# The dense columns of the first top layer: multiplied early and added by VectorE, or multiplied at the end with the rest

**Profiler page.** The page is one execution under the profiler, slowest core; times in us unless marked ns, Lnnn a source line. Parts: engine busy times, 40 slices in busy tenths (PEclk is TensorE's granted clock), DMA queues, the critical chain, the costliest instruction groups (busy, mean ns, idle before and its releaser), DMA issues.

```text
span 634.6 us, 7697 instructions
## 1 busy us (share of the span) xinstructions
PE 607.1 (96%) x1956; PEld 367.8 (58%) x1956; DVE 561.0 (88%) x511; ACT 296.7 (47%) x343; POOL 445.7 (70%) x310
## 2 busy tenths in 40 slices
PE   4489899999999999999999999999999999999998
PEld 1135446566666666566666656666666656566553
DVE  0459897999999999999999999999999999989882
ACT  2223454545364454545374554546463544534333
POOL 5768684878888796978888787978888763802120
PEclk9989999999999999999999999999999999999999
DMA  7699979896979697896979697887979795947500
GB/s 237 145 227 245 239 196 245 199 233 160 248 160 241 159 248 207 205 251 158 238 169 251 155 257 179 222 235 169 241 163 248 165 249 152 225 107 194 136 1 0
DMA packets 100937, 123.15 MB, mean 194 GB/s; under 512 B 41453, under 2 KB 44514, under 8 KB 100666
## 3 DMA queue, kind: packets, MB, share of 16 engines
q1 hardware_dynamic: 95802, 121.69, 76.2%
q0 software_dynamic: 5120, 1.29, 1.8%
HBM read 119.95 MB, written 2.98 MB: 194 GB/s over the span
## 4 chain that ended last, share of the span: by engine, by line
PE 79%; POOL 9%; issue 3%; DVE 3%; DMA 3%; SPq 1%; ACT 1%; POOLq 0%; ACTq 0%; DVEq 0%
PE acc L777 37%; PE acc L753 30%; PE acc L738 10%; POOL emb L463 5%; DMA emb<-table,rows_first 1%; POOL hlb L484 1%; DMA xT<-emb 1%; DVE zf L560 1%; PE zs L861 1%; DMA xb<-xT 1%; POOL z L265 1%; POOL hl L273 1%; SPq L356 1%; DVE zs L560 1%; DVE z L265 1%
## 5 line engine op out<-in xcount | busy, mean ns | idle before, releaser
L753 PE MATMUL acc<-hl,w_sb 128*128 128x512 f32 x640 | 235.2, 489 | 1.4 <-ACT hl L909 0.8
L560 DVE TENSOR_TENSOR zf<-xrep,h 128x1024 f32<-128x1024 f32 x160 | 193.7, 1211 | 19.1 <-ACT h L879 18.8
L909 ACT CAST hl<-zs 128x1024 fp32r<-128x1024 f32 x112 | 113.6, 1014 | 178.4 <-DVE zs L560 143.0
L753 PEld LDWEIGHTS acc<-hl,w_sb 128*128 128x128 f32 x640 | 120.4, 189 | 96.0 <-issue 60.6
L484 POOL TENSOR_TENSOR hlb<-zb,hlb 128x1024 fp32r<-128x1024 f32 x48 | 114.1, 2377 | 80.7 <-ACT hlb L902 80.3
L463 POOL DMA_INDIRECT emb<-table,rows_sb x130 | 131.2, 1009 | 39.2 <-issue 34.7
L777 PE MATMUL acc<-zf,w1f_sb 128*128 128x512 f32 x320 | 151.3, 595 | 3.2 <-DVE zf L560 3.2
L777 PE MATMUL acc<-zf,w2f_sb 128*128 128x512 f32 x320 | 151.0, 594 | 2.3 <-DVE zf L560 2.3
L273 POOL TENSOR_TENSOR hl<-z,hl 117x1024 fp32r<-117x1024 f32 (+1 forms) x56 | 118.6, 2119 | 37.5 <-ACT hl L891 37.5
L588 DVE TENSOR_TENSOR hl<-zs,hl 128x1024 fp32r<-128x1024 f32 x112 | 136.3, 1217 | 8.0 <-ACT hl L909 7.3
L560 DVE TENSOR_TENSOR zs<-xrep,h 128x1024 f32<-128x1024 f32 x112 | 136.7, 1221 | 0.0
(11 more groups left out here) (54 smaller groups left out, 213.1 us busy)
## 6 DMA issues: line engine op xcount, KB each, us to landing
xrep<-xT SPq DMA_DIRECT2D x304, 256.0 KB, 5.4
xb<-xT SPq DMA_DIRECT2D x105, 234.0 KB
xrep<-xT SPq DMA_DIRECT2D x32, 128.0 KB
xa<-xT SPq DMA_DIRECT2D x16, 234.0 KB
emb<-table,rows_sb POOLq DMA_INDIRECT x130
xT<-emb SPq DMA_DIRECT2D x16, 72.0 KB, 2.3
pre_dram<-xrep SPq DMA_DIRECT2D x1, 1024.0 KB, 7.9
xrep<-pre_dram SPq DMA_DIRECT2D x1, 1024.0 KB, 9.3
```

Of the source, the lines that this page charges most:

```text
L560: dve.tensor_tensor(dst, in0, h_of[layer][:].unsqueeze(1).to_broadcast([P, H, CN]), ALU.mult).then_inc(made, 1)
L753: mm = pe.matmul(bank[:], w[:, part_w, g, u, :], parts[:, part_z, u, :], start=False, stop=(stop and u == H - 1))
L909: act.copy(hl[:, made[0] % HL_RING, 0], zs[:, made[0] % 2]).then_inc(hi_made, 1)
```

**Old kernel.**

| | before |
|---|---|
| time, median of 3 runs | 635.42 us |
| the profiled execution's own time / its span | 636.44 us / 634.6 us |
| granted TensorE clock | 0.997 |
| TensorE busy | 607.1 us (96%) |
| VectorE busy | 561.0 us (88%) |
| GpSimd busy | 445.7 us (70%) |
| ScalarE busy | 296.7 us (47%) |
| share of the chain that ended last | TensorE 79%, GpSimd 9% |

**Computes.**

```python
# _cin, for each of 3 layers (W: 39*Fk x 128)
z = jnp.einsum('bfd,bgd->bfgd', x, h)
cur = relu(jnp.einsum('bfgd,fgl->bld', z, Wr) + b[None, :, None])
# layers 0 and 1: h = cur[:, :64], direct = cur[:, 64:]; layer 2: direct = cur
...
z = concatenate(outs, axis=1).sum(-1)                 # 512 x 256
h = jnp.concatenate([z, dense_ctx], axis=1)           # 512 x 272
h = jnp.maximum(h @ W_top1 + b_top1, 0.0)             # 272 x 512
h = jnp.maximum(h @ W_top2 + b_top2, 0.0)             # 512 x 256
y = h @ W_top3                                        # 256 x 1
```

**Change tried.** The dense part is no longer multiplied first. Its weights (16 x 512) and inputs (16 x 512) are loaded where the early result was loaded again, and for each output tile a pass over 16 rows opens the accumulation in PSUM that the two other passes continue. The copies by ScalarE, the store to DRAM, the load from it and the additions by VectorE are gone, and with them the wait of one load of chunk 1 for the store. ScalarE's ReLU reads PSUM.

```diff
-            sp.dma_start(wt1d_sb, wt1[2 * P:, :]).then_inc(dense_in, 16)
-            sp.dma_start(dense_sb, denseT).then_inc(dense_in, 16)
...
-            sp.wait_ge(pre_left, TOP // P)
-            sp.dma_start(pre_dram.ap(), xr1[0]).then_inc(pre_stored, 16)
...
-                        load_xrep(0, 1, range(1, DOUBLE))
-                        sp.wait_ge(pre_stored, 16)
-                        sp.sem_inc(copies_begun, 1)
-                        load_xrep(0, 1, range(1))
+                        load_xrep(0, 1, early)
...
-            sp.dma_start(xr[1], pre_dram.ap()).then_inc(top_in, 16)
+            sp.dma_start(wt1d_sb, wt1[2 * P:, :]).then_inc(top_in, 16)
+            sp.dma_start(dense_sb, denseT).then_inc(top_in, 16)
...
-            dve.wait_ge(top_in, 5 * 16)
-            for m in range(TOP // P):
-                dve.wait_ge(top_done, m + 1)
-                dve.tensor_tensor(pre_sb[:, m, :], top_banks[m][:], pre_sb[:, m, :], ALU.add).then_inc(top_sum, 1)
...
+            def dense_pass(m, c0, c1):
+                pe.matmul(top_banks[m][:, c0:c1], wt1d_sb[:, m * P:(m + 1) * P], dense_sb[:, c0:c1], start=True,
+                          stop=False)
+
             def top1_pass(m, k, c0, c1):
                 return pe.matmul(top_banks[m][:, c0:c1], wt1_sb[:, k, m * P:(m + 1) * P],
-                                 (sums01, sums2)[k][:, c0:c1], start=(k == 0), stop=(k == 1))
+                                 (sums01, sums2)[k][:, c0:c1], start=False, stop=(k == 1))
-            pe.wait_ge(dense_in, 32)
-            for m in range(TOP // P):
-                pe.matmul(zs[:, m // 2, m % 2, :], wt1d_sb[:, m * P:(m + 1) * P], dense_sb, start=True,
-                          stop=True).then_inc(dense_done, 1)
...
                         for m in range(2):
+                            dense_pass(m, 0, B - CB)
                             for k in range(2):
                                 top1_pass(m, k, 0, B - CB)
...
             for m in range(TOP // P):
+                dense_pass(m, B - CB if m < 2 else 0, B)
                 top1_pass(m, 0, B - CB if m < 2 else 0, B)
...
-            for m in range(TOP // P):
-                act.wait_ge(dense_done, m + 1)
-                act.copy(pre_first[:, m, :], zs[:, m // 2, m % 2, :]).then_inc(pre_left, 1)
...
-                act.wait_ge(top_sum, m + 1)
-                act.activation(top1[:, m, :], pre_sb[:, m, :], ACT.Relu,
+                act.wait_ge(top_done, m + 1)
+                act.activation(top1[:, m, :], top_banks[m][:], ACT.Relu,
                                bias=bt1_sb[:, m:m + 1]).then_inc(top_relu, 1)
```

More of the change, by code:

```diff
@@ L84, in build @@
         xT = nc.dram_tensor("xT", [CHUNKS * XROWS, CN], F32, kind="Internal")
-        pre_dram = nc.dram_tensor("pre_dram", [P, TOP // P * B], F32, kind="Internal")
         ids_sb = sb("ids_sb", [P, CHUNKS * NG], I32)
@@ L135, in build @@
         wt2_sb = xr[0][:, 2 * TOP:2 * TOP + TOP // P * TOP2].rearrange("p (k m) -> p k m", m=TOP2)
[L136 to L141, removed]
+        wt1d_sb = xr[1][0:DENSE, 0:TOP]
+        dense_sb = xr[1][0:DENSE, TOP:TOP + B]
         top1 = zf_flat[:, 0:TOP // P * B].rearrange("p (m b) -> p m b", b=B)
@@ L167, in build @@
         top_in = sem("top_in")
[L168 to L172, removed]
         top_small_in = sem("top_small_in")
@@ L794, in layer12 @@
                     pool_passes(3, stop=True)
+            def dense_pass(m, c0, c1):
+                pe.matmul(top_banks[m][:, c0:c1], wt1d_sb[:, m * P:(m + 1) * P], dense_sb[:, c0:c1], start=True,
+                          stop=False)
             def top1_pass(m, k, c0, c1):
                 return pe.matmul(top_banks[m][:, c0:c1], wt1_sb[:, k, m * P:(m + 1) * P],
-                                 (sums01, sums2)[k][:, c0:c1], start=(k == 0), stop=(k == 1))
-            pe.wait_ge(dense_in, 32)
-            for m in range(TOP // P):
-                pe.matmul(zs[:, m // 2, m % 2, :], wt1d_sb[:, m * P:(m + 1) * P], dense_sb, start=True,
-                          stop=True).then_inc(dense_done, 1)
+                                 (sums01, sums2)[k][:, c0:c1], start=False, stop=(k == 1))
             pe.wait_ge(picks_in, 16)
             pe.wait_ge(xa_first, 16)
-            pe.wait_ge(pre_left, TOP // P)
             for t in range(T0):
@@ L831, in pair @@
                     else:
-                        pe.wait_ge(top_in, 5 * 16)
+                        pe.wait_ge(top_in, 6 * 16)
                         pe.wait_ge(sums01_done, CHUNKS - 1)
```

**Predicted.** The prediction took TensorE to bound the end and the chain through GpSimd's gathers the start. From 635.4 us it added 2.2 (end passes) and 0.6 (early passes) and subtracted 0.9 (start): 637.3 us, range 635.2 to 639.0.

**Effect.** The edit cost 1.3% of the run time.

The changed kernel takes 642.99 us (median of 4 runs, 642.59 to 644.40) where the kernel before takes 635.23 us (4 runs, 633.87 to 636.41): 1.0131 times as long (95% interval 1.0108 to 1.0153), 7.8 us more. The prediction of 637.3 us had the direction right, but the time lies above its range, which ended at 639.0 us. Both profiled executions (643.13 and 636.44 us) show nearly the whole difference in their spans, 641.3 against 634.6 us.

The account below looks back on a forecast made before the run.

Parts of the forecast that it names:

- TensorE sets the time at the end: End of the run: the chain of waits goes from the first top layer's passes straight into the second top layer.
- removing VectorE's additions gives almost nothing: End of the run: VectorE's additions run beside the last first-top-layer passes, so taking them out gains almost nothing.
- The term for the passes at the end: First top layer, end of the run: a third set of passes, paid by its columns, adds 2.2 us.
- The early passes: Dense passes over 480 columns before the last chunk's layer 2: 1.6 us, 1.0 us absorbed as slack, 0.6 us stays.
- The start: Start of the run: without the 1 MB store, GpSimd's stretched gathers win 0.9 us of an excess of 1.5 us.
- The strongest way to the other side: Start: DMA queue moves up about 4 us, GpSimd's stretch and VectorE's 3.1 us wait go; about 635.1 us, or 634.5.

**Why the prediction was right in its direction and wrong in its size.**

The forecast was 637.3 us, 1.9 us more than before, with a range up to 639.0 us; the changed kernel takes 642.99 us, 7.8 us more. The change replaces an early product of the 16 dense rows, stored in DRAM and added by VectorE, with 16-row passes on TensorE among the 128-row passes of the first top layer. The main cause of the 7.8 us is the end of the run, where TensorE sets the time: the end stretch, from the last chunk's layer 2 to the second top layer, grew from 4.33 to 11.00 us in the traces, 6.7 us more. Of that, 3.3 us are TensorE's clock, which fell to 1.2 GHz, 2.2 us the added columns and 1.2 us the changes between 16 and 128 rows. That the clock fell there is measured; why it fell stays open.

Runs that undo the parts one at a time give their prices. The "rest of the run" below is the stretch from the first pass of the first top layer, between the last chunk's layers 1 and 2, to the start of the end stretch.

| kernel | end stretch, us | over before | rest of the run, us | over before | both | median over the kernel before, us |
|---|---|---|---|---|---|---|
| before | 4.33 | | 19.77 | | | |
| dense in 128 rows (zeros) | 6.49 | 2.16 | 20.12 | 0.35 | 2.5 | 2.86 |
| 16 rows, passes together | 6.88 | 2.55 | 20.51 | 0.74 | 3.3 | 3.36 |
| dense in 64 rows, alternating | 7.73 | 3.40 | 20.91 | 1.14 | 4.5 | 4.50 |
| changed kernel, 16 rows, alternating | 11.00 | 6.67 | 20.90 | 1.13 | 7.8 | 7.76 |

The stretches come from one trace of each kernel, the last column from the medians; "both" and the medians agree within 0.4 us. A second trace of the changed kernel, its longest execution (645.52 us), has 12.67 us for the end stretch and 20.90 us for the rest, so the clock's share varies.

- **That TensorE sets the time at the end, and that removing VectorE's additions gives almost nothing, was right.** The reading was that the second top layer waits for TensorE's passes and not for VectorE. The whole change without any dense pass, and so also without the additions, takes 634.63 us against 634.53 us, and its end stretch is 4.32 us as before.
- **The term for the passes at the end was mis-sized: 2.2 us forecast, 6.7 us in the trace.** The step added a third set of passes at the price of its columns, as "a pass is paid by its columns", however few its rows. For columns alone this holds: with zeros up to 128 rows the added set took 2.16 us, and 16-row passes one behind the other took the same 1.80 us for four records as 128-row ones. What it left out is that the passes alternate. With 64 and 128 rows in turn, or with 16 and 128 rows while the clock stayed up, the end stretch took 7.73 and 7.72 us. That is eight changes of the row count for 1.2 us, 0.16 us each on average: 0.11 us at the first pass of 512 columns, 0.19 to 0.20 us at the other three, 0.11 to 0.19 us at the small ones. The weight loads show where this time goes: between 128-row passes the next weights start to load 0.40 us ahead of their matmul, behind the one that runs; after a 16-row pass the load starts with the matmul, and one load takes 0.19 us. Not every change of rows costs this: where 21 matmuls over 117 rows stand between 128-row ones in the kernel before, they take 4.81 us, 0.23 us each like the 128-row ones beside them, and the four records that follow take the usual 1.72 us. The Trainium skill, in "TensorEngine Tiling (Array Packing)", Key Properties, says that changing the tiling mode drains TensorE. The rows are in line with it, if a pass over 16 or 64 rows counts as another mode than one over 128, which no run here shows by itself: 0.33 instead of 0.14 us for the first pass after a change, and no hole between passes over the same number of rows.
- **The clock was left out of the sum altogether.** The sum took all passes at full clock. It was 1.00 over the end of the kernel before, and nothing in that trace announced a fall. In the changed kernel it was 0.50 for 6.8 us, though TensorE's records show no idle time; against 7.7 us at full clock that is 3.3 us. Of the seven kernels traced, the clock fell at the end only in the changed one, in both of its traces, the second time for 9.5 us. It stayed at 1.00 in the profiles with 64 and 128 rows alternating, with the 16-row passes together, and with 128 rows throughout. The mean clock over an execution says the same: 0.992 or less in seven of nine executions of the changed kernel, never under 0.997 in twenty with 64 or 128 rows, and 0.995 or 0.997 in seven with the 16-row passes together. So the fall was seen only where few rows and frequent changes came together. That undoing either one brings the clock back is likely, not shown: those variants ran on chip 1, the repeat of the changed kernel on chip 13, and the chip of its first runs isn't recorded, so the chip may have a part in it. The zeros in the added rows are another thing that no run separates from their number. The Trainium skill, in "TensorE: Matmul & The Clock Gate", What's actually happening, says that the clock is gated between 1.2 and 2.4 GHz by how busy the engine has lately been. The trace has these two levels, but its records show TensorE busy all the time before and during the fall, so they do not tell why it falls. The fall isn't certain either: with only the early dense passes put together, on chip 13, two of four executions (639.75 and 640.23 us) had a mean clock of 0.997, as the kernel before mostly has, and two (643.47 and 644.54 us) had less, 0.995 and 0.992.
- **The early passes: 0.6 us forecast, 1.1 us in the trace.** The step was right that a part is hidden behind VectorE's products and a part is not. But this stage, with two dense passes added to its four others, took 5.6 us instead of 3.2 us, 2.4 us more and not 1.6, for the same changes between 16 and 128 rows; 1.3 us of it were absorbed, where 1.0 us had been counted. With zeros up to 128 rows only 0.35 us remained.
- **The start: 0.9 us of gain forecast, none measured.** The step that failed is that the slow gathers on GpSimd (1.94 us instead of 0.95) were put down to the 1 MB store that landed then. Without the store the gathers still took 1.83 and 1.94 us, and six of them 9.2 us from first start to last end (9.0 before). VectorE's wait for GpSimd behind them was 3.1 us in both traces. What slows the gathers isn't known. The profiled execution reached the end stage 1.1 us earlier (598.54 against 599.62), but executions scatter there: the seven profiled executions with the new start reached it between 596.7 and 601.0 us. The medians decide: with no dense pass the kernel takes 0.1 us more than before (0 plus or minus 1.1 us). A gain of 0.9 us isn't excluded by this interval, but the excess it was to come from is still there.
- **The strongest way to the other side** came true in its first half only. It was that the loads behind the store would move up by 4 us and take GpSimd's stretch and VectorE's wait of 3.1 us with them. The loads did move up, by 4.3 us (52.94 against 57.21), but the slow gathers and the wait stayed, so it won nothing.

**What to carry to other kernels.**

Count not only a matmul's columns but also how often passes over few rows (16 or 64 here) alternate with passes over 128. Passes over few rows belong one behind the other, or filled with zero rows up to 128. Here that alone brought the kernel from 7.8 to 3.4 and 2.9 us over the one before. An extra pass at the end of a kernel, where nothing else runs, costs its full time, while the detour over a store, a load and additions on an engine that isn't the bottleneck cost nothing measurable here, so it wasn't worth removing at that price.

**What the runs showed of the hardware.**

- A change between a 16- or 64-row pass and a 128-row one cost 0.19 to 0.20 us at 512 columns (two records in 1.05 instead of 0.86 us; 0.11 us at the first of them, 1.05 instead of 0.94 us), the same for 64 rows as for 16. Between passes over 16 rows nothing was lost, nor between 117 and 128 rows (four records in 1.72 us after either). After a 16-row pass the next weights, 0.19 us a load, were not loaded ahead as they are between 128-row passes.
- TensorE's clock fell from 2.4 to 1.2 GHz in the middle of 100% busy time, while 16-row and 128-row passes ran in turn, and came back 6.8 us later (over 9.5 us in another execution), while 128-row passes ran. With 64 rows, 48 of them zeros, in place of 16 and the same holes it did not fall in the trace, and the mean clock was 0.997 or 1.000 in all ten executions; these ran on chip 1, the repeat with 16 rows on chip 13.
- A gather near 59 to 60 us took 1.94 us, about twice its usual 0.94 us, with and without the 1 MB store beside it; the one ahead of it took 1.20 us with the store and 1.83 us without. What slows them isn't known.
